# Silu on ScalarE in place of tanh and a VectorE product, with table sets loaded by hand

### What is the reference?

```python
def ffn(x):
    gate, up = x @ (w_gate / 127).T, x @ (w_up / 127).T        # 128 -> 384
    return (silu(gate) * up) @ (w_down / 127).T                # 384 -> 128

x = x + 0.5 * ffn(layernorm(x))
x = x + attention(layernorm(x))     # causal, 16 query heads, 4 key heads of 8; softmax, LayerNorm, Wo
x = x + 0.5 * ffn(layernorm(x))
```

### What does the change do?

ScalarE applies Silu to the gate and writes the product tile `h` itself. The tile `th` and the eight `gated` steps of VectorE are gone, and the gate's PSUM bank is handed on by the `silu` step. The constant factors are adapted. Three table loads are written by hand: the set with Silu at the start, the set with Exp right behind the fourth front Silu, and the set with Silu again right behind the last Exp. The orders are otherwise as they were.

```diff
-TANH_SCALE = 0.5 * 128.0 / 127.0
-FFN_SCALE = 0.25 * (128.0 / 127.0) ** 3
+SILU_SCALE = 128.0 / 127.0
+FFN_SCALE = 0.5 * (128.0 / 127.0) ** 2
...
-... "gate": "gated", "up": "hmul", ...
+... "gate": "silu", "up": "hmul", ...
...
+SILUS = [s[1:] for s in SCALAR if s[0] == "silu"]
+LAST_EXP = [s[1:] for s in SCALAR if s[0] == "exp"][-1]
...
         @block.scalar
         def _(act):
             activate, copy = nc.scalar.activation, nc.scalar.copy
+            nc.scalar.preload_act_table_set("silu_and_others")
...
-            def tanh(f, i):
+            def silu(f, i):
                 act.wait_ge(*after("gate", f, i))
-                return activate(ffn[f]["th"][:, i, :], bank("gate", f, i)[:, 0:HIDDEN], ACT.Tanh, scale=TANH_SCALE)
+                last = activate(ffn[f]["h"][:, i, :], bank("gate", f, i)[:, 0:HIDDEN], ACT.Silu, scale=SILU_SCALE)
+                if (f, i) == SILUS[TILES - 1]:
+                    nc.scalar.preload_act_table_set("exp_and_others")
+                return last
...
             def exp(i, e):
                 act.wait_ge(*after("logits", i, e))
-                return activate(probs[i][:, e, :], bank("logits", i, e), ACT.Exp)
+                last = activate(probs[i][:, e, :], bank("logits", i, e), ACT.Exp)
+                if (i, e) == LAST_EXP:
+                    nc.scalar.preload_act_table_set("silu_and_others")
+                return last
...
-            def gated(f, i):
-                F = ffn[f]
-                dve.wait_ge(*after("tanh", f, i))
-                return v.scalar_tensor_tensor(out=F["h"][:, i, :], in0=F["th"][:, i, :], scalar=1.0,
-                                              in1=bank("gate", f, i)[:, 0:HIDDEN], op0=ALU.add, op1=ALU.mult)
-
             def hmul(f, i, c):
                 F, (a, z) = ffn[f], FFN_PARTS[f, i][c]
                 dve.wait_ge(*after("up", f, i))
-                dve.wait_ge(*after("gated", f, i))
+                dve.wait_ge(*after("silu", f, i))
                 return v.tensor_tensor(F["hu"][:, i, P * a:P * z], F["h"][:, i, P * a:P * z], bank("up", f, i)[:, P * a:P * z], ALU.mult)
```

More of the change, by code:

```diff
@@ L61 @@
 SCALAR_ORDER = """
-    high.ln1.0 gate_up_weights.0 high.ln1.1 high.ln1.3 tanh.front.0 tanh.front.1 masks.0 tanh.front.3 q_weights.0
-    down_weights.0 high.ln1.2 tanh.front.2 turned.ln2.1 k_high.1 q_high.1 turned.ln2.0 v_copy.1 k_high.0 q_high.0 turned.ln2.3
+    high.ln1.0 gate_up_weights.0 high.ln1.1 high.ln1.3 silu.front.0 silu.front.1 masks.0 silu.front.3 q_weights.0
+    down_weights.0 high.ln1.2 silu.front.2 turned.ln2.1 k_high.1 q_high.1 turned.ln2.0 v_copy.1 k_high.0 q_high.0 turned.ln2.3
     v_copy.0 q_high.3 spread_copy.1 k_high.3 turned.ln2.2 v_copy.3 q_high.2 k_high.2 spread_copy.2 v_copy.2 spread_copy.0
@@ L67 @@
     turned.inner.1 exp.3.0 o_copy.0 exp.3.1 exp.3.3 turned.inner.2 exp.3.5 exp.3.4 turned.inner.0 exp.3.2 exp.3.9 exp.3.10
-    exp.3.8 exp.3.7 high.ln3.1 exp.3.6 exp.3.11 exp.3.12 exp.3.14 exp.3.13 o_copy.3 high.ln3.2 tanh.back.1 tanh.back.2
-    turned.inner.3 high.ln3.0 tanh.back.0 high.ln3.3 tanh.back.3
+    exp.3.8 exp.3.7 high.ln3.1 exp.3.6 exp.3.11 exp.3.12 exp.3.14 exp.3.13 o_copy.3 high.ln3.2 silu.back.1 silu.back.2
+    turned.inner.3 high.ln3.0 silu.back.0 high.ln3.3 silu.back.3
 """
@@ L72 @@
     stats.ln1.0 aggr.ln1.0 stats.ln1.1 stats.ln1.2 aggr.ln1.1 norm.ln1.0 stats.ln1.3 aggr.ln1.3 norm.ln1.1 low.ln1.0
-    norm.ln1.3 low.ln1.1 aggr.ln1.2 bkv_high.0 bkv_low.0 bq_scaled.0 norm.ln1.2 low.ln1.3 gated.front.0 gated.front.1
-    hmul.front.1.0 gated.front.3 hmul.front.3.0 hmul.front.0.0 residual.front.1 stats.ln2.1 aggr.ln2.1 low.ln1.2
-    residual.front.3 stats.ln2.3 residual.front.0 aggr.ln2.3 norm.ln2.1 stats.ln2.0 aggr.ln2.0 gated.front.2 hmul.front.2.0
+    norm.ln1.3 low.ln1.1 aggr.ln1.2 bkv_high.0 bkv_low.0 bq_scaled.0 norm.ln1.2 low.ln1.3
+    hmul.front.1.0 hmul.front.3.0 hmul.front.0.0 residual.front.1 stats.ln2.1 aggr.ln2.1 low.ln1.2
+    residual.front.3 stats.ln2.3 residual.front.0 aggr.ln2.3 norm.ln2.1 stats.ln2.0 aggr.ln2.0 hmul.front.2.0
     norm.ln2.0 norm.ln2.3 k_low.1 q_low.1 residual.front.2 stats.ln2.2 aggr.ln2.2 v_diag.1 k_low.0 q_low.0 v_diag.0 norm.ln2.2
@@ L82 @@
     attend.0 stats.inner.0 aggr.inner.0 x_att.2 stats.ln3.2 x_att.0 stats.ln3.0 aggr.ln3.0 aggr.ln3.2 norm.ln3.1 norm.ln3.2
-    low.ln3.1 norm.ln3.0 low.ln3.2 recip.3 attend.3 stats.inner.3 aggr.inner.3 gated.back.1 low.ln3.0 x_att.3 stats.ln3.3
-    aggr.ln3.3 hmul.back.1.0 gated.back.0 norm.ln3.3 gated.back.2 low.ln3.3 hmul.back.2.0 residual.back.1 hmul.back.0.0
-    gated.back.3 hmul.back.3.0 hmul.back.3.1 residual.back.2 residual.back.0 residual.back.3
+    low.ln3.1 norm.ln3.0 low.ln3.2 recip.3 attend.3 stats.inner.3 aggr.inner.3 low.ln3.0 x_att.3 stats.ln3.3
+    aggr.ln3.3 hmul.back.1.0 norm.ln3.3 low.ln3.3 hmul.back.2.0 residual.back.1 hmul.back.0.0
+    hmul.back.3.0 hmul.back.3.1 residual.back.2 residual.back.0 residual.back.3
 """
@@ L124 @@
 MIX_BANK = 7
-FREED_BY = {"scores": "rmax", "logits": "exp", "bias": "bo_all", "wo_mean": "wo_centred", "gate": "gated", "up": "hmul", "down": "residual",
+FREED_BY = {"scores": "rmax", "logits": "exp", "bias": "bo_all", "wo_mean": "wo_centred", "gate": "silu", "up": "hmul", "down": "residual",
             "q": "q_low", "q_spread": "spread_copy", "kv": "v_copy", "mturn": "m_rows", "oturn": "attend", "proj": "x_att"}
@@ L211, in macaron @@
         turned = {n: sb(f"{n}_turned", [TILES, P]) for n in ("ln2", "inner")}
-        ffn = {f: dict(th=sb(f"{f}_th", [TILES, HIDDEN]), h=sb(f"{f}_h", [TILES, HIDDEN]),
+        ffn = {f: dict(h=sb(f"{f}_h", [TILES, HIDDEN]),
                        hu=sb(f"{f}_hu", [TILES, HIDDEN])) for f in ("front", "back")}
@@ L511, in _ @@
             run = dict(gate_up_weights=gate_up_weights, down_weights=down_weights, q_weights=q_weights, masks=masks_, high=high_,
-                       turned=turned_, tanh=tanh, q_high=q_high, spread_copy=spread_copy, k_high=k_high, v_copy=v_copy, m_rows=m_rows,
+                       turned=turned_, silu=silu, q_high=q_high, spread_copy=spread_copy, k_high=k_high, v_copy=v_copy, m_rows=m_rows,
                        exp=exp, o_copy=o_copy)
@@ L635, in _ @@
             run = dict(bq_scaled=bq_scaled, bkv_high=bkv_high, bkv_low=bkv_low, wo_g=wo_g_, wo_centred=wo_centred_, bo_all=bo_all_, stats=stats, aggr=aggr,
-                       norm=norm, low=low_, gated=gated, hmul=hmul, residual=residual, q_low=q_low, k_low=k_low,
+                       norm=norm, low=low_, hmul=hmul, residual=residual, q_low=q_low, k_low=k_low,
                        v_diag=v_diag_, rmax=rmax, m_all=m_all_, recip=recip, attend=attend, x_att=x_att_)
```

### Where does the old version spend its time?

The page is one execution under the profiler, slowest core; times in us unless marked ns, Lnnn a source line. Parts: engine busy times, 40 slices in busy tenths (PEclk is TensorE's granted clock), DMA queues, the critical chain, the costliest instruction groups (busy, mean ns, idle before and its releaser), DMA issues.

```text
span 74.1 us, 1876 instructions; the slowest of 8 cores (72.1 to 74.1 us)
## 1 busy us (share of the span) xinstructions
PE 62.8 (85%) x704; PEld 43.3 (58%) x704; DVE 53.6 (72%) x151; ACT 39.6 (53%) x93; POOL 21.1 (29%) x53
## 2 busy tenths in 40 slices
PE   3122949999898999999999999998999999968970
PEld 0000829998787676535574536575655786845950
DVE  1264279667877999999989889996686521978960
ACT  6004437013258735764838759559699995521200
POOL 7165500043489589000000000001266620232000
PEclk9999999999999999999999999999999999999999
DMA  0959810000000000000000000000000000000112
GB/s 8 205 141 286 239 77 0 0 0 0 0 4 9 0 0 4 4 0 9 0 0 0 0 0 9 0 0 0 9 0 0 0 9 0 0 0 0 42 31 78
DMA packets 1593, 2.16 MB, mean 29 GB/s; under 512 B 176, under 2 KB 1072, under 8 KB 1584
## 3 DMA queue, kind: packets, MB, share of 16 engines
q1 hardware_dynamic: 1584, 2.03, 11.1%
HBM read 1.77 MB, written 0.26 MB: 27 GB/s over the span
## 4 chain that ended last, share of the span: by engine, by line
PE 58%; DVE 14%; DMA 10%; ACT 8%; issue 3%; SPq 2%; POOL 1%; DVEq 0%
PE banks L289 55%; DMA params<-packed 10%; DVE m_part L608 7%; ACT probs L505 6%; PE banks L315 3%; PE banks L430 1%; SPq L264 1%; DVE attended L624 1%; POOL inner_rstd L654 1%; DVE back_hu L579 1%; DVE ln_low L567 1%; DVE rden L619 1%; ACT ln_turned L469 1%; ACT ln_high L465 1%; SPq L269 1%
## 5 line engine op out<-in xcount | busy, mean ns | idle before, releaser
L505 ACT ACTIVATE probs<-banks 128x512 f32<-128x512 f32 x36 | 19.5, 606 | 5.5 <-PE banks L289 5.4
L608 DVE TENSOR_REDUCE m_part<-banks 128x4 f16<-128x512 f32 (+3 forms) x36 | 20.6, 620 | 0.9 <-PE banks L289 0.6
L289 PE MATMUL banks<-k_diag,q_rows 128*128 128x512 f16 (+3 forms) x40 | 11.6, 349 | 0.1
L289 PE MATMUL banks<-q_rows,k_diag 128*128 128x512 f16 (+1 forms) x40 | 11.4, 359 | 0.1
L289 PE MATMUL banks<-probs,v_diag 128*32 128x128 f32 (+1 forms) x320 | 11.2, 267 | 0.1
L289 PE MATMUL banks<-ln_high,wgu_s 128*128 128x128 f16 x48 | 8.1, 252 | 2.8 <-DVE ln_low L567 1.4
L289 PEld LDWEIGHTS banks<-probs,v_diag 128*32 128x32 f32 x320 | 7.3, 109 | 4.2 <-issue 2.2
L650 POOL TENSOR_SCALAR inner_var<-inner_mv 128x1 f32<-128x1 f32 x4 | 0.9, 218 | 28.6 <-DVE inner_mv L557 28.5
L289 PE MATMUL banks<-ln_low,wgu_s 128*128 128x128 f16 x48 | 8.1, 254 | 0.0
L289 PEld LDWEIGHTS banks<-ln_high,wgu_s 128*128 128x128 f16 x48 | 5.5, 115 | 4.2 <-ACT wgu_s L449 1.5
L289 PE MATMUL banks<-masks_b 128*128 128x128 bf16 (+1 forms) x32 | 7.4, 246 | 0.0
(11 more groups left out here) (81 smaller groups left out, 102.0 us busy)
## 6 DMA issues: line engine op xcount, KB each, us to landing
wgu_i<-wgu SPq DMA_DIRECT2D x1, 384.0 KB, 5.0
params<-packed SPq DMA_DIRECT2D x1, 352.5 KB, 7.4
params<-packed SPq DMA_DIRECT2D x1, 320.5 KB, 7.1
params<-packed SPq DMA_DIRECT2D x1, 256.0 KB, 2.8
out<-y SPq DMA_DIRECT2D x4, 64.0 KB, 1.6
wd_i<-wd SPq DMA_DIRECT2D x1, 192.0 KB, 6.0
params<-packed SPq DMA_DIRECT2D x1, 160.0 KB, 7.0
params<-packed SPq DMA_DIRECT2D x1, 64.0 KB, 1.9
```

What stands on the lines that cost most here:

```text
L289: return mm(ps, w, x, start=start, stop=True, skip_group_check=True)
L505: return activate(probs[i][:, e, :], bank("logits", i, e), ACT.Exp)
L608: return v.tensor_reduce(o, bank("scores", i, c)[:, 0:ROWS * (z - a)].rearrange("p (a u b k) -> p a b u k", a=PAIRS, b=IN_PAIR, k=KB), AX. ...
```

### How long did it take before?

| | |
|---|---|
| time, three runs | 74.78, 75.26, 75.58 us (median 75.26) |
| span of the profiled execution, slowest core | 74.1 us (no separate time of that execution is recorded) |
| spans of the 8 cores | 72.1 to 74.1 us |
| TensorE matmuls busy | 62.8 us (85% of the span) |
| VectorE busy | 53.6 us (72%), 151 instructions |
| ScalarE busy | 39.6 us (53%), 93 instructions |
| chain that ended last | TensorE 58%, VectorE 14%, DMA 10%, ScalarE 8% |
| granted TensorE clock | 0.998 to 1.000 on all cores |

### Faster or slower?

Run time went up by 2.6%.

The changed kernel took 77.03 us (median of 4 runs, 76.40 to 77.47) against 75.42 us (median of 4 runs) for the kernel before: ratio 1.0257, with an interval of 1.0145 to 1.037. Measured again, with 6 runs against 17, it took 76.99 us against 75.73: ratio 1.0188, interval 1.0135 to 1.0241. It is slower, and the second figure is the better known one: about 1.4 us, between 1.0 and 1.8 us.

What follows compares the result with a forecast made beforehand. The prediction took TensorE and what it waits for to set the end; two inner loads add 1.05 + 0.5 us, less 0.15 us returned, making 1.4 us and 76.7 us, between 75.7 and 77.3 us.

Steps and rivals of the forecast that it cites:

- the first inner load, behind the fourth front activation: Behind the front activation ending at 18.15 us, the load would end at about 19.43 and move the turned-tile copy by 1.05 us.
- the delay then runs through the attention almost whole: After the turned-tile copy, the chain goes on without much slack, so of 1.05 us only about 0.15 us is taken back.
- the load behind the last exponential: After the last Exp, 61.32 to 62.60 us; delays the mixed-sums copy, begun at 62.09, by 0.5 us toward last attention output.
- Silu takes the time of tanh: At the gate activations on ScalarE, Silu was assumed to cost the 0.49 us of tanh.
- the lighter VectorE gives 0.15 us back beside the first load: After the first delay, about 0.15 us is taken back for the product VectorE no longer does beside it.
- the last gated product buys little at the tail: At the tail, the 0.55 us product finishes under TensorE's gapless 2.46 us run, so removing it buys little.
- the sum: Whole kernel: 1.05 + 0.5 - 0.15 = 1.4 us slower, so 76.7 us.
- The rival by which the middle, held by VectorE, swallows the first delay, and the shorter gate chain repays the second: Middle swallows most of the first delay, tail repays the second: 75.2 us, not slower; no chance of its own given.

### Why the prediction came out as it did

The main cause of the measured outcome is the two table loads inside the run: with these two alone put into the kernel before, it took 77.17 us against 75.84, ratio 1.0179, and the whole change has 1.0188. The direction and the mechanism of the loads were forecast; what the lighter VectorE gives back was mis-sized and wrongly placed.

- That the first inner load, behind the fourth front activation, delays the copy of the turned LayerNorm tile by 1.05 us: right. It began 1.31 instead of 0.23 us after the fourth front activation, 1.08 us more; the difference of 0.03 us is the gap at both ends of the load. With this load alone the kernel was slower by a factor of 1.0109 (1.007 to 1.0147).
- That the delay then runs through the attention almost whole: right. Of 1.08 us 0.06 came back up to the last copy of the mixed sums, some 44 us later.
- That the load behind the last exponential costs 0.5 us, since ScalarE had waited there for 0.77 us anyway: right. It cost 0.54 us in the trace, and with it alone the ratio was 1.0077 (1.0029 to 1.0124).
- That Silu takes the time of tanh: right, 0.49 us each. The Trainium skill, ScalarE: Activation LUTs, says under "Step-by-step: what each stage is for" that the time per element is the same whatever the function; the trace agrees.
- That the lighter VectorE gives 0.15 us back beside the first load, and that the last gated product buys little at the tail, because TensorE is busy there without a gap: this is the step that missed. The lighter VectorE gave nothing in the first place (the kernel with the first load alone and the product kept has the same slack, 0.07 us), and 0.24 us at the tail, where the sum had no term. I had read the run of 18 down products, 2.46 us without a break in the merged row, as full. It was not: the weight loads for its last six products had waited 0.15 us for VectorE, and once the last gated product came out of the way, the same 18 took 2.23 us. The kernel with tanh straight into `h`, no product and no inner loads gained 0.23 us there and nothing elsewhere.
- The sum was 1.4 us; the terms read from the traces are 1.08 + 0.54 - 0.06 - 0.24 = 1.32 us, and the better measurement gives 1.42 us (1.02 to 1.83). That 1.4 and 1.42 agree so well is partly luck: the sum gave back 0.15 us where the traces have 0.30, and its loads were 0.07 us too small together. The first measurement, 1.0257, would be 1.9 us, more than the forecast had; no term in the traces is left for the 0.5 us above it, and repeated on more runs it came down to 1.0188. The range of 75.7 to 77.3 us holds the median of 77.03, but left little room above for the scatter of the slowest of eight cores: single runs reached 77.47 us.
- The rival by which the middle, held by VectorE, swallows the first delay, and the shorter gate chain repays the second, fell in its first half: only 0.06 of 1.08 us was swallowed. Its second half was true in part: the tail repaid 0.24 of 0.54 us. The rest of the 3.7 us less work on VectorE became idle time. At the back, for example, the row for VectorE's normalization of the last tile in the changed kernel's timeline now shows a wait of 0.54 us for GpSimd, where a gated product had filled the same gap:

```profile
68.91 0.35 DVE L571 TENSOR_SCALAR ln_xn<-x_att,ln_mv,ln_rstd 128x128 f32<-128x128 f32 x1 [0.54 <-POOL ln_rstd L657]
```

One figure could have led the forecast astray. The Trainium skill, ScalarE: Activation LUTs, "What ACT_TABLE_LOAD costs", gives 1283 ns for the load and another 1380 ns for a drain, 2.66 us for each switch of sets. The trace agrees on the 1.28 us and not on the drain: in both real switches of the changed kernel the next copy begins 1.29 and 1.30 us after the load's start. By that page the first copy would have come about 1.4 us later than it did, an estimate from its two figures; the measurement decides.

### What carries over to other kernels?

At the four places tried here a table load behaved like any other instruction in ScalarE's order: its price there was what it outlasted the wait that stood there anyway, and at the two places of the change the kernel paid it, because the chain of waits ran through the step behind it. The same two loads cost 1.36 us at the places of the change, and nothing that could be measured where ScalarE was idle for 1.99 and 1.87 us (ratio 1.0017, 0.9956 to 1.0078). Before a function is bought with a switch of table sets, look for such a wait between its last use and the next function's first; and count work taken from an engine only where the chain of waits runs through that engine.

A merged row of matmuls with no wait in front can still hold waits inside. Look at the row of the weight loads beside it, where the wait of 0.15 us showed here, and compare its length with the same count elsewhere before calling it full: the same 18 products took 2.46 and 2.23 us.

### What was unexpected in the hardware?

The front stage runs at two speeds, and in each of the eight kernels' traces the slowest core is the one whose first turned copy comes last. In the kernel before the first turned copy began between 16.45 and 18.38 us on the eight cores, while the stretch from there to the last output was 53.4 us on all of them. Timelines of TensorE of the kernel before, core 1 (the quickest), then core 5 (the slowest), the same gate and up products:

```profile
11.44 0.31 PE L289 MATMUL banks<-ln_high,wgu_s 128*128 128x128 f16 x1
...
12.00 0.22 PE L289 MATMUL banks<-ln_high,wgu_s 128*128 128x128 f16 x1
12.06 0.22 PE L289 MATMUL banks<-ln_low,wgu_s 128*128 128x128 f16 x1
12.12 0.22 PE L289 MATMUL banks<-ln_high,wgu_s 128*128 128x128 f16 x1
```

```profile
12.02 0.31 PE L289 MATMUL banks<-ln_high,wgu_s 128*128 128x128 f16 x1
12.13 0.31 PE L289 MATMUL banks<-ln_low,wgu_s 128*128 128x128 f16 x1
12.23 0.31 PE L289 MATMUL banks<-ln_high,wgu_s 128*128 128x128 f16 x1
...
14.68 2.61 PE L289 MATMUL banks<-wd_s,front_hu 128*128 128x128 f32 x12
```

The starts are 0.056 us apart on core 1 from 11.7 us on, and 0.107 us apart on core 5; on core 5 the closer spacing is seen only at 17.1 us. At one column per clock, 128 columns in 0.107 us is close to the pace of 1.2 GHz and in 0.056 us to that of 2.4 GHz, yet the granted clock stands at 1.00 in every microsecond from 8 to 19 us on both cores. Ahead of these products TensorE had been idle for 0.35 us on core 1 and for 1.10 us on core 5. The idle time just ahead does not decide it: on cores 2 and 7 there was none, and they kept the wide spacing to the last of these products, at 12.57 and 12.54 us. The cause stays open. What is shown is that the cores spread by almost 2 us up to the first turned copy and by less than 0.1 us behind it.
